# A two-layer LoRA/MoE kernel: another load order, c0A split in quarters by GpSimd, the last products without pairs

## The edit

It loads f0A in front of c0A. TensorE computes M1 right behind f0A's transposes, and puts the transposes of the rows, x4 and x5 between M1 and its narrow columns. c0A is split in four quarters: GpSimd makes the high parts, VectorE the low ones, each with a count of its own. H of tiles 0 and 1 is put in front of the spreading of the ids. At the end tiles 0 to 3 use the stacked operand too, so that no pairs are left.

```diff
# SyncE
+            sp.dma_start(f0A_sb[:, :], er_rows(f0A)).then_inc(ld["f0A"], 16)
             sp.dma_start(c0A_sb[:, :, :, :]..., four_rows(c0A)).then_inc(ld["c0A"], 16)
-            sp.dma_start(f0A_sb[:, :], er_rows(f0A)).then_inc(ld["f0A"], 16)
# GpSimd
+            pool.wait_ge(ld["c0A"], 16)
+            for j in range(C):
+                nc.gpsimd.tensor_copy(c0A_split[0][:, j, :, :], c0A_sb[:, :, j, :]).then_inc(c0A_hi_made, 1)
             repack("c0A", c0A_sb, c0A_er[:, :, :, :])
# ScalarE
-            f0W_chunk(0)
-            act.wait_ge(ld["c0A"], 16)
-            nc.scalar.copy(c0A_split[0][:, :, :, :], c0A_sb[...].rearrange("p e j r -> p j e r")).then_inc(hi_ready, 1)
-            for j in range(1, C):
+            for j in range(C):
                 f0W_chunk(j)
             H_half(0)
             t = take("f0A")
             free("f0A", nc.scalar.copy(f0T_narrow[:, :, 0:ER], cols(t, ER)))
+            act.wait_ge(m1_wide_done, 1)
+            nc.scalar.copy(M1[0][:, :], wide[1][:, :]).then_inc(hi_ready, 1)
             ...  # copies of small and rows
-            act.wait_ge(m1_wide_done, 1)
-            nc.scalar.copy(M1[0][:, :], wide[1][:, :]).then_inc(hi_ready, 1)
+            x_tile(4)
+            x_tile(5)
             act.wait_ge(m1_narrow_done, 1)
             nc.scalar.copy(M1_narrow[:, :], cbank[3][:, 0:N0]).then_inc(narrow_ready, 1)
-            x_tile(4)
-            x_tile(5)
...
-            mixed_T("m0", GROUPS[0])
+            stacked_T("m0", GROUPS[0])
# VectorE
-            f0W_low(0)
-            low("c0A", c0A_split[1][:, :, :, :], c0A_sb[...].rearrange("p e j r -> p j e r"), c0A_split[0][:, :, :, :])
-            for j in range(1, C):
+            for j in range(C):
+                if j == C - 1:
+                    for k in range(C):
+                        dve.wait_ge(c0A_hi_made, k + 1)
+                        nc.vector.tensor_tensor(c0A_split[1][:, k, :, :], c0A_sb[:, :, k, :], c0A_split[0][:, k, :, :].bitcast(F32),
+                                                ALU.subtract).then_inc(c0A_lo_made, 1)
                 f0W_low(j)
...
-            mixed_low("m0", GROUPS[0])
+            stacked_low("m0", GROUPS[0])
# TensorE
-            spread_ids()
             h0(0, range(0, TPB))
+            spread_ids()
             h0(0, range(TPB, HALF))
             ...  # transposes of f0W and f0A
+            last = split_products(wide[1][:, :], ..., "c0A", chunks, chunks)   # M1, now with a wait per quarter
+            last.then_inc(m1_wide_done, 1)
             ...  # transposes of small and rows
-            last = split_products(wide[1][:, :], ..., "c0A", chunks, chunks)
-            last.then_inc(m1_wide_done, 1)
+            pe.wait_ge(ld["xh1"], 16)
+            x_tile(4)
+            x_tile(5)
             ...  # M1's narrow columns
-            pe.wait_ge(ld["xh1"], 16)
-            x_tile(4)
-            x_tile(5)
             pe.wait_ge(narrow_ready, 1)
             log0(0)
...
-            mixed_T("m0", 4, GROUPS[0])
+            stacked_T("m0", 4, GROUPS[0])
...
-            y_back([0, 1])
-            y(0, 0)
+            y_back([0])
+            y_stacked("m0", 0)
+            y_back([1])
+            y_stacked("m0", 1)
             y_back([2])
             gated_T("b2", 6, GROUPS[2])
             y_back([3])
             mid(2)
             stacked_T("m1", 7, GROUPS[1])
-            y(0, 2)
+            y_stacked("m0", 2)
+            y_stacked("m0", 3)
```

More of the change, by code:

```diff
@@ L68, in adaln_ffn_two_layers @@
     XS = [f"x{i}" for i in range(TILES)]
-    SPLITS = ["c0B", "x0", "x1", "x2", "x3", "fW0", "c0A", "fW1", "fW2", "fW3", "H0", "M1", "x4", "x5", "x6", "x7", "f0B", "a0", "H1", "f1B", "a1", "m0",
+    SPLITS = ["c0B", "x0", "x1", "x2", "x3", "fW0", "fW1", "fW2", "fW3", "H0", "M1", "x4", "x5", "x6", "x7", "f0B", "a0", "H1", "f1B", "a1", "m0",
               "m1", "m6", "m7"]
@@ L157, in adaln_ffn_two_layers @@
         mixed = sb("mixed", [P, TILES, ER4])
-        mixedT = pair("mixedT", [P, HALF * P])
-        stackedT = sb("stackedT", [P, HALF * P], F32R)
+        stackedT = sb("stackedT", [P, N], F32R)
         out_sb = x_sb
@@ L173, in adaln_ffn_two_layers @@
         consts_made = sem("consts_made")
+        c0A_hi_made = sem("c0A_hi_made")
+        c0A_lo_made = sem("c0A_lo_made")
         batch_row_made = sem("batch_row_made")
@@ L244, in tokens @@
             return slice(tiles[0] * P, (tiles[-1] + 1) * P)
[L246 to L252, removed]
         def er(w, j):
@@ L378, in gated_T @@
                 nc.scalar.copy(gatedT[0][:, tokens(tiles)], t[:, 0:len(tiles) * P]).then_inc(hi_ready, 1)
-            def mixed_T(name, tiles):
-                t = take(name)
-                nc.scalar.copy(mixedT[0][:, halves(tiles)], t[:, 0:len(tiles) * ER4]).then_inc(hi_ready, 1)
             def stacked_T(name, tiles):
                 t = take(name)
-                nc.scalar.copy(stackedT[0:ER4, stacked(tiles)], t[0:ER4, 0:len(tiles) * P]).then_inc(hi_ready, 1)
+                nc.scalar.copy(stackedT[0:ER4, tokens(tiles)], t[0:ER4, 0:len(tiles) * P]).then_inc(hi_ready, 1)
             def gated_T1(name, tiles):
@@ L401, in _ @@
                 x_full(i)
-            f0W_chunk(0)
-            act.wait_ge(ld["c0A"], 16)
-            nc.scalar.copy(c0A_split[0][:, :, :, :], c0A_sb[:, :, :, :].rearrange("p e j r -> p j e r")).then_inc(hi_ready, 1)
-            for j in range(1, C):
+            for j in range(C):
                 f0W_chunk(j)
@@ L665, in gated_low @@
                 low_T(name, gatedT[1][:, s], gatedT[0][:, s], len(tiles) * P)
-            def mixed_low(name, tiles):
-                s = halves(tiles)
-                low_T(name, mixedT[1][:, s], mixedT[0][:, s], len(tiles) * ER4)
             def stacked_low(name, tiles):
-                low_T(name, stackedT[ER4:P, stacked(tiles)], stackedT[0:ER4, stacked(tiles)], len(tiles) * P, ER4)
+                low_T(name, stackedT[ER4:P, tokens(tiles)], stackedT[0:ER4, tokens(tiles)], len(tiles) * P, ER4)
             def gate0(h):
@@ L695, in _ @@
             low_T("c0B", c0BT[1][:, :, :], c0BT[0][:, :, :], ER)
-            dve.wait_ge(ld["ids"], 32)
-            dve.wait_ge(setup_step, 3)
-            nc.vector.tensor_copy(ids_f[0:BPT, :], ids_i[:, :]).then_inc(ids_ready, 1)
             for i in range(HALF):
+                if i == 2:
+                    dve.wait_ge(ld["ids"], 32)
+                    dve.wait_ge(setup_step, 3)
+                    nc.vector.tensor_copy(ids_f[0:BPT, :], ids_i[:, :]).then_inc(ids_ready, 1)
                 x_tile(i)
@@ L715, in _ @@
             H_half(0)
-            f0W_low(0)
-            low("c0A", c0A_split[1][:, :, :, :], c0A_sb[:, :, :, :].rearrange("p e j r -> p j e r"), c0A_split[0][:, :, :, :])
-            for j in range(1, C):
+            for j in range(C):
[4 more added lines that the diff above has]
+                                                ALU.subtract).then_inc(c0A_lo_made, 1)
                 f0W_low(j)
@@ L780, in split_products @@
                 for c in range(n):
+                    if a_lo == "c0A":
+                        pe.wait_ge(c0A_hi_made, c + 1)
                     if b_hi:
@@ L783, in split_products @@
                     nc.tensor.matmul(dst, a[c][0], b[c][0], start=start and c == 0, stop=False, skip_group_check=True)
-                if a_lo:
+                if a_lo and a_lo != "c0A":
                     pe.wait_ge(lo_ready, split_count(a_lo))
                 for c in range(n):
+                    if a_lo == "c0A":
+                        pe.wait_ge(c0A_lo_made, c + 1)
                     nc.tensor.matmul(dst, a[c][1], b[c][0], start=False, stop=False, skip_group_check=True)
@@ L847, in stacked_T @@
                 done(name, transposes(fill(name), len(tiles), lambda k: mixed[:, tiles[k], :]))
[L849 to L853, removed]
             def x1T(h, chunks):
@@ L900, in y_back @@
                                          is_transpose=True, start=(at == 0), stop=False, skip_group_check=True)
[L902 to L913, removed]
             def y_stacked(name, i):
@@ L923, in y_stacked @@
                     w = slice(at, at + n)
-                    nc.tensor.matmul(b, stackedT[:, stacked([i])], f1BT[0][:, w], start=False, stop=False, skip_group_check=True)
-                    nc.tensor.matmul(b, stackedT[:, stacked([i])], f1BT_lo_upper[:, w], start=False, stop=True,
+                    nc.tensor.matmul(b, stackedT[:, tokens([i])], f1BT[0][:, w], start=False, stop=False, skip_group_check=True)
+                    nc.tensor.matmul(b, stackedT[:, tokens([i])], f1BT_lo_upper[:, w], start=False, stop=True,
                                      skip_group_check=True).then_inc(y_done, 1)
@@ L935, in _ @@
                 x_tile(i)
+            h0(0, range(0, TPB))
             spread_ids()
-            h0(0, range(0, TPB))
             h0(0, range(TPB, HALF))
@@ L943, in _ @@
```

(5 more changed lines are left out.)

## The program it belongs to

```python
def layer0(x):                                   # E = 8 experts, R = 16
    h = einsum('bnr,bor->bno', einsum('bni,bri->bnr', x, c0B[ids0]), c0A[ids0])
    combine = top2_softmax(h @ f0Wr.T)           # normalised over the two
    lora = einsum('ner,eor->no', einsum('nd,erd->ner', h, f0A) * combine[:, :, None], f0B) * 2
    return x + h @ f0W.T + f0b + lora

def layer1(x):
    gates = top2_softmax(x @ c1Wr.T + 5 * onehot(ids1))
    h = x @ c1W.T + 2 * einsum('bter,bte,eor->bto', einsum('btd,erd->bter', x, c1A), gates, c1B)
    g4 = top2_softmax(h @ f1Wr.T)                # 4 experts
    return x + einsum('ter,te,eor->to', einsum('tf,erf->ter', h, f1A), g4, f1B) * 4
```

## The kernel as it stood

| | |
|---|---|
| time, three runs | 69.48 us median (69.37 to 71.22) |
| profiled execution: its own time | 70.26 us |
| profiled execution: span | 68.5 us |
| granted TensorE clock | 1.0 of full speed |
| TensorE matmul busy | 63.3 us, 92% |
| TensorE weight load busy | 56.3 us, 82% |
| VectorE busy | 41.8 us, 61% |
| ScalarE busy | 29.9 us, 44% |
| GpSimd busy | 4.3 us, 6% |

### One profiled run, no edit

One profiled execution on the slowest core, in us unless ns is written; L12 is line 12 of the kernel. 1 busy time (PEld: TensorE's weight loads), 2 busy tenths in 40 slices (PEclk: granted clock), 3 DMA queues, 4 the chain that ended last, 5 costly groups with the idle time before them and its releaser, 6 DMA issues.

```text
span 68.5 us, 1175 instructions
## 1 busy us (share of the span) xinstructions
PE 63.3 (92%) x406; PEld 56.3 (82%) x406; DVE 41.8 (61%) x176; ACT 29.9 (44%) x65; POOL 4.3 (6%) x17
## 2 busy tenths in 40 slices
PE   3996999899999999999999999999999999999900
PEld 3985999698999998798789999878998896867800
DVE  4205974991469950474779924899588849586120
ACT  0706994990589518678001006103010223759620
POOL 4500000300004600000000000000000000000000
PEclk9999999999999999999999999999999999999999
DMA  0998999999993000000000000000000000164982
GB/s 0 291 365 234 346 333 272 282 415 412 290 259 59 0 0 0 0 0 10 5 0 0 0 0 5 0 0 0 0 0 0 0 10 0 77 230 159 339 327 99
DMA packets 7330, 8.25 MB, mean 120 GB/s; under 512 B 4036, under 2 KB 4296, under 8 KB 7196
## 3 DMA queue, kind: packets, MB, share of 16 engines
q1 hardware_dynamic: 6892, 7.52, 35.0%
q10 hardware_dynamic: 432, 0.66, 2.7%
HBM read 6.07 MB, written 2.10 MB: 119 GB/s over the span
## 4 chain that ended last, share of the span: by engine, by line
PE 76%; DMA 13%; SPq 4%; issue 1%; ACT 1%
PE c L873 16%; DMA f0A_sb<-in_L_ffn_A_dram 13%; PE t L773 8%; PE w L783 5%; PE w L787 5%; PE w L791 5%; PE w L975 5%; PE c L899 3%; PE c L836 3%; PE c L883 3%; PE c L791 3%; PE c L787 3%; PE c L783 3%; PE c L773 3%; PE w L899 3%; PE c L961 1%
## 5 line engine op out<-in xcount | busy, mean ns | idle before, releaser
L873 PE MATMUL c<-Q,xT 128*128 128x204 f32 x64 | 11.9, 337 | 0.0
L873 PEld LDWEIGHTS c<-Q,xT 128*128 128x128 f32 x64 | 10.9, 190 | 0.1
L346 ACT ACTIVATE expd<-shifted 128x32 f32<-128x32 f32 (+2 forms) x8 | 1.8, 222 | 11.6 <-DVE shifted L626 8.7
L646 DVE SCALAR_TENSOR_TENSOR gated<-picked,inv,c 128x128 f32<-128x128 f32 x16 | 4.6, 344 | 0.1
L819 PE MATMUL w<-gatedT 128*128 128x128 f32 x12 | 2.9, 434 | 1.1 <-DVE gatedT L687 1.1
L659 DVE SCALAR_TENSOR_TENSOR xT<-c,bcol,xT 128x512 f32<-128x512 f32 x4 | 2.9, 748 | 1.5 <-PE c L791 1.5
L378 ACT CAST gatedT_hi<-t 128x512 fp32r<-128x512 f32 x2 | 1.2, 586 | 5.9 <-PE t L773 5.9
L975 PE MATMUL w<-ppT,c1W_sb 128*128 128x68 f32 x32 | 3.7, 273 | 0.0
L390 ACT COPY gatedT<-t 128x256 f32<-128x256 f32 (+1 forms) x3 | 1.3, 444 | 5.4 <-PE t L773 5.4
L659 DVE SCALAR_TENSOR_TENSOR xT<-w,bcol,xT 128x512 f32<-128x512 f32 x4 | 3.0, 749 | 1.1 <-PE w L791 1.1
L975 PEld LDWEIGHTS w<-ppT,c1W_sb 128*128 128x128 f32 x32 | 3.7, 192 | 0.0
(11 more groups left out here) (177 smaller groups left out, 152.8 us busy)
## 6 DMA issues: line engine op xcount, KB each, us to landing
out_dram<-x_sb SPq DMA_DIRECT2D x7, 256.0 KB, 2.5
f0W_sb<-in_L_ffn_W_base_dram SPq DMA_DIRECT2D x1, 1024.0 KB, 7.6
x_sb<-in_x_dram SPq DMA_DIRECT2D x1, 1024.0 KB, 8.3
c1W_sb<-in_L_cond_W_dram SPq DMA_DIRECT2D x1, 1024.0 KB, 11.3
x_sb<-in_x_dram ACTq DMA_DIRECT2D x2, 256.0 KB, 4.1
x_sb<-in_x_dram SPq DMA_DIRECT2D x2, 256.0 KB, 4.5
c0B_sb<-in_L_cond_B_dram SPq DMA_DIRECT2D x1, 256.0 KB, 3.1
c0A_sb<-in_L_cond_A_dram SPq DMA_DIRECT2D x1, 256.0 KB, 8.6
```

The costliest lines, as they stand in the source:

```text
L646: last = nc.vector.scalar_tensor_tensor(out=gated[:, tiles[k], :].rearrange("p (e r) -> p e r", r=R), in0=pk[:, k, :].unsqueeze(2).to_broa ...
L873: last = nc.tensor.matmul(cbank[i // TPB][:, o:o + NQ], xT[:, c, i * P:(i + 1) * P], Q[:, c, :], start=(c == 0 and i % TPB == 0), stop=(c ...
```

## A guess before measuring

From about 13 us TensorE's own work was taken as the bound; front 0.44 + 0.5 - 0.25 - 0.3 = 0.4 us, end 0.1 us twice, under 0.05 given back: 0.6 us below 69.48, so 68.9 us, range 68.3 to 69.7.

## Measured

Slower: a run takes 0.6% more time than it did.

| | before | after |
|---|---|---|
| time, median | 69.77 us (69.37 to 71.22, 8 runs) | 70.05 us (69.93 to 70.27, 8 runs) |
| ratio, after to before | | 1.006, 95% interval 1.0032 to 1.0089 |
| profiled execution: own time, span | 70.26 us, 68.5 us | 70.17 us, 68.4 us |
| TensorE matmul, weight load busy | 63.3, 56.3 us | 63.6, 57.3 us |
| VectorE, ScalarE, GpSimd busy | 41.8, 29.9, 4.3 us | 42.4, 29.5, 5.3 us |

The kernel became slower by 0.6%, or 0.42 us; 0.8% faster was forecast. The ratio is that of the fast executions alone and leaves out the two slow ones of before (70.48 and 71.22 us), which the medians of the table, 0.28 us apart, count. (The profiled execution of before took 70.26 us, its median is 69.77, so its span can't be set against 68.4 us; stretches within the two traces can.)

What follows compares the result with a forecast made beforehand.

Steps and rivals of the forecast that it cites:

- The gains at the start: Start of the kernel, up to log0: two waits removed, two smaller new ones added, 0.4 us gained in all.
- TensorE's wait for f0A: Start: TensorE's weight loads stood still until f0A had landed; loading f0A first should remove this, 0.44 us.
- a wait for the rows' load: Start: transposes of f0A and the rows took 1.38 us against 0.87; moving the rows behind M1 should save 0.5 us.
- c0A's lateness: Before M1: c0A lands last and GpSimd must cast a quarter first, a new wait of 0.25 us.
- the exposed copy: Before log0: the copy of M1's narrow columns to SBUF, once hidden behind transposes, stands bare, costing 0.3 us.
- The end: End of the kernel: two stacked tiles and their transposes take 1.39 us against 1.48, 0.1 us less, twice.
- The pairs: End, TensorE: a pair of tiles cost 0.89 us and its transposes 0.59; stacking should save 0.1 us, twice.
- four transposes of m0 in place of two: End, TensorE: the two extra transposes of m0 should give back under 0.05 us.
- VectorE's step: End: the longer m0 step on VectorE and ScalarE should fall into their idle time, so cost nothing.
- The strongest way to slower: Before M1: GpSimd takes 0.7 us a quarter, M1 shifts about 2 us, 71.0 us; slower by over 2% got 0.03.

## Afterwards

### Why the prediction was wrong

It forecast 68.9 us, 0.6 us less than 69.48 (the median of the first three runs); measured were 70.05 us against 69.77. In what follows M1 is the product of c0A and f0W; its narrow columns are a smaller product that needs c0A, f0A and a router weight; log0 are the logits of layer 0 for the first half of the tokens, which need the narrow columns; x4 and x5 are the transposes of two tiles of x, which need none of these; the rows' transposes are those of the small weights.

**The main cause.** The new order behind f0A puts the copy of M1's narrow columns between two products that need each other, with nothing for TensorE to do meanwhile. Kernels that differ in this order alone show what it costs: with the loads as before it took the ratio to the kernel before from 0.9973 to 1.0057, with the new loads from 0.9964 to 1.0060, so 0.8 to 1.0% of 69.8 us, 0.6 to 0.7 us. That the bare copy is the largest part of it is read from the traces: with its hand-overs and the slow first product behind it, it holds 0.60 us of TensorE's chain of waits. Moving only x5 back behind the narrow columns returned 0.26 us, which fits, but its interval overlaps that of the change.

**The gains at the start: counted too high, and from one trace.** The prediction summed 0.44 us for TensorE's wait for f0A and 0.5 us for a wait for the rows' load, less 0.25 us for c0A's lateness: 0.69 us. In the trace of the kernel before, 0.75 us in front of M1 was waiting, not 0.94: the 0.44 was idle time of the weight loads, where the products themselves stood still for 0.25, and the 0.5 held 0.2 us by which f0A's transposes started slowly behind that same stop (0.67 us, in a stream 0.48). f0W's transposes began 0.14 us later after the change, so M1 started 0.61 us earlier, the 0.73 us of the moved rows apart. And the wait is not there each time: with only the end of the kernel changed, f0A had landed in time, and 0.33 us of waiting stood in front of M1; with the new order and the old loads there was no wait for f0A either. In the medians the new loads brought 0.1% or less in either order, within the noise. The 0.25 us for c0A came in another way. In the trace after the change GpSimd had cast all of c0A (four quarters in 1.01 us, as estimated) before M1 began; what came late was the low part, on VectorE, and that wait lies inside M1, 0.19 us.

**The step that failed: the exposed copy, priced at 0.3 us.** The mechanism was named, and the copy and its hand-overs measured 0.34 us. But the term was the copy alone. Behind the wait log0's eight products took 1.19 us on the chain, where they take 0.93 in a stream, 0.26 us more: the first took 0.38 us in full, where in a stream each adds 0.116. Ahead of it x5's transposes waited for the bank that ScalarE's copy of the small rows frees, 0.11 us. Between M1's end and log0's end 0.74 us were lost, the same in all four traces with the new order that leave x4 and x5 there (4.19 to 4.20 us for 3.46 us of work), and another 0.19 in M1. With 0.93 lost for 0.61 gained, log0 ended 0.32 us later. Set against only 0.33 us of waiting to be gained, as in the other trace with the old front, the same 0.93 leave a net loss of 0.60, an estimate from two traces that is near the 0.6 to 0.7 us by which the medians differ. The Trainium skill ("TensorE: Matmul & The Clock Gate", Step-by-step: what each phase is for) says that the drain of one product overlaps the filling of the next in a stream, and that an isolated one can't hide it. The traces fit that, with 1.19 us against 0.93, but don't part the drain from whatever else a stop costs.

**A sum of two-sided terms was read as safe.** The old order's gaps in front of M1 were waits for loads. They also absorbed what came late before them: in the kernel before with only its end changed, f0W's transposes came 0.4 us later than in the kernel before, and M1 still started at 14.63 us, as before at 14.62. In the trace of the change no such wait stands in front of M1, so a delay of the loads or of H of the first half would go through to the end. In the change with the pairs put back the second four products of M1 started at 14.47 behind VectorE's chain of low parts, and log0 ended at 20.80.

**The end: near the forecast in size, as far as it shows, and wrong in mechanism.** Forecast were 0.2 us less on TensorE. The end alone gave 0.27%, 0.2 us, with an interval from 0.58% faster to 0.03% slower; taking the new end out of the change cost 0.59%, 0.4 us. But TensorE's path from log0 to the last copy stayed at 45.0 us in every kernel. The pairs did go cheaper, by 0.1 us each, and a later group of two transposes took 0.22 us, not 0.34; but four transposes of m0 in place of two took 0.59 us, not 0.40, where under 0.05 was forecast, and tile 6's transposes waited longer for VectorE's gate (0.35, not 0.25), where VectorE's step was to fall into idle time. What did change lies in the stores: with single tiles the DMA engines were less busy when the last store came (share 0.43 to 0.45 in the microsecond before the last copy in the six kernels without pairs, 0.82 and 0.83 in the two with them), and it landed 2.1 us after its issue in all six, not 2.4 to 2.5. That the one brings the other fits all eight traces and was not tested by itself. The Trainium skill ("DMA: Bandwidth & Descriptors", in the table Where the ~2 µs actually goes) puts most of some 2 us of such a time on the receipt of the write. No store took less than 1.9 us in these traces, which is in line with such a floor; what fills it they don't show. What the change saved is above it.

**The strongest way to slower**, GpSimd at 0.7 us a quarter and 71.0 us, did not happen: a quarter took 0.25 us.

### What to carry to other kernels

Before reordering an engine that is busy 92% of the time, write down for each product what it reads, who makes it, and what the busy engine does meanwhile; independent work such as a transpose is worth most between a product and the copy of its result. Price a bare hand-over as the copy plus the slow first product behind it, here 0.34 + 0.26 us. A wait for a load is read from more than one execution before it is put into a sum: here it was 0.75 us in one trace and 0.33 in another with the same front. One that also absorbs other delays is worth less to remove than it looks, and work moved in front of a late arrival on an in-order engine (VectorE here) holds up all that stands behind it.

### What the runs showed of the hardware

- GpSimd cast 128x128 float32 to fp32r, strided in, in 0.25 us each in a row (four in 1.01 us), and in 1.12 us for four in the trace where VectorE subtracted on the same data meanwhile.
- c0A was there for GpSimd at times from 11.66 to 12.71 us in five executions in which it was loaded behind f0A by the same load instructions: its landing moved by 1 us from one execution to another.
- Six products of 64 rows, in pairs on the two halves of the array, took 0.89 us, and the four transposes behind them 0.59 us in place of 0.44; four products of all 128 rows took 0.94 us and left the next group at 0.44. In these traces the slower stretch behind the half-array group belongs to its price.
- Eight float32 products of 136 columns took 0.93 us in a stream and 1.19 us behind a stop; the first of them took 0.38 us in full, the others 0.28.
